# New slot positions and a shared f16 split in a Mamba and mixture-of-experts layer on eight cores

## The chip, the cores and the metric

The kernel runs on all 8 NeuronCores of one Trainium2 chip, each with one of the 8 batch rows and the same weights. The cores don't exchange anything. The metric is the device time in microseconds of the slowest core.

## The reference, cut to what matters

For one batch row `x` has 1024 tokens of 256 features:

```
h   = layernorm(x) * (1 + ca) + sa
p   = h @ W_in + b_in;  x_ssm, x_gate = split(p)
xc  = silu(causal depthwise conv, 4 taps, of x_ssm)
dt  = softplus(xc @ W_dt + b_dt);  B, C = split(xc @ W_bc + b_bc)
for each of 16 states n:  h_n[t] = h_n[t-1] * exp(dt[t] * A_n) + dt[t] * xc[t] * B_n[t];  y[t] += h_n[t] * C_n[t]
a   = layernorm((y + xc * D) * silu(x_gate) @ W_out + b_out + h)
x   = x + ga * a
h2  = layernorm(x) * (1 + cb) + sb;  xn = layernorm(h2)
abel = gelu(xn @ aw1 + ab1) @ aw2 + ab2                 # 1024 hidden units
moe  = top 2 of 6 experts, each gelu(xn @ ew1 + eb1) @ ew2 + eb2   # 512 hidden units each
rot  = moe @ expm(G0) @ expm(G1) @ expm(G2) @ expm(G3)
out  = x + gb * (h2 + mix of abel and rot by a sigmoid gate)
```

## The kernel before

The 1024 tokens are cut into `NC` = 4 chunks of 256. The work of each engine is written out by hand as one loop over slots, from `SLOT0` to `SLOT1`; slot `16 c + n` does step n of the scan of chunk c, for n = 0 to 15, and the parts of the other stages that stand at this n. `at(slot)` (L185) says which chunk each stage has in a slot: `f` is the chunk whose front part (norm, input projection, conv, dt, B/C) is prepared one chunk ahead, `sc` the one being scanned, `b` the one behind it, whose output projection and norms are made, `m` and `q` the chunk and slot of the feed-forward part, which begins `FFN0` = 4 slots after `b`'s chunk starts, and `z` the chunk that is finished. Nothing is scheduled by a tool: the engines run their own instruction streams in order and meet at semaphores.

- Scan step g (VectorE, `step`): `u_bank` = dtx times a row of B that TensorE has spread over the partitions (L1340), two scans of 128x256 (L1346), and the product with C into one of `SUMS` = 3 places (L1352). GpSimd adds the product to `y` (L548). ScalarE makes the decays `exp(dt * A)` for the steps ahead (`decay`, L905), at most `RING` = 9 in store. `between()` is what VectorE does between the two scans of a step.
- Front of chunk f: transposes "t", projection "j", conv as taps on ScalarE (L909) and sums on GpSimd (L503), tanh (L1021), `silu` on VectorE (L1185), "d" and "bc" on TensorE, exp and ln on ScalarE, `dts` and `dtx` on GpSimd, and `split_bc` (L1192). Chunk 0's front runs ahead of the scan, in slots below 0.
- Back of chunk b: GpSimd multiplies `sg` by `y` (L528), TensorE projects ("o", L688), and VectorE does `back(b, 0)` to `back(b, 3)`: the sum `res` (L1206) with statistics, then two norms, then `xb` (L1237). Between two of them GpSimd makes the rstd (L470, L472). "x" transposes and ScalarE writes `xn` and `xnT` (L964); `input_low` (L1243) makes its low half.
- All f16 products are made from a high and a low half: gelu writes `full` in f32 and `hid` in f16, and `hidden_low` subtracts them (L492 on GpSimd, L1249 on VectorE). 16 half groups a chunk, at q = 0 to 3 and 8 to 11; `low_by_v` says whose a group is: VectorE's for the odd ones of the last chunk, else GpSimd's. At q = 4 to 7 and 12 to 15 the second matrices follow (L774, L778), which VectorE takes out of `ep` (L1256, L1265).
- One PSUM bank, `misc`, serves all small products; `MISC` is the list of its uses with slot and place in the slot (EARLY, AMID, LATE), and each use waits until the one ahead of it has been read.
- The weights of the feed-forward part come in 16 pieces of 512 KB through the two buffers `stg`: ScalarE scales one (L873) and rounds it to f16 (L875), GpSimd makes the low half (L560), and SyncE loads the next into the buffer. `PIECE_SLOTS` says in which slot each stands: two before slot 0, five in chunk 0, nine in chunk 1.
- The four matrix exponentials run as 56 rounds on TensorE (`FILL`), their PSUM results taken by ScalarE (L861) and VectorE; the rotation chain of four rounds (L626, taken at L868) stands in one slot, 18 (`CHAIN`).

## Time and profile before

| what | us |
|---|---|
| three runs: median (lowest to highest) | 546.76 (542.0 to 550.06) |
| profiled execution, own time | 543.55 |
| its span on the slowest core | 541.6 |
| spans of the eight cores | 527.4 to 541.6 |
| PE, DVE, ACT, POOL busy on that core | 384.5, 343.0, 309.7, 254.6 |

The profile names TensorE PE, VectorE DVE, ScalarE ACT and GpSimd POOL; PEld is TensorE's weight load. L12 is line 12 of the kernel. A group in a profile row is line, engine, operation, output<-inputs and their shapes. Matmuls overlap, so the durations of a group add up to more than the time it takes.

### The profile page before, as it was taken

The numbers are of one execution on the slowest core, as the hardware profiler recorded it, in microseconds if no ns is written. First come the engines' busy times: TensorE is split into PE (matmuls) and PEld (weight loads), VectorE is DVE, ScalarE is ACT, GpSimd is POOL, SyncE is SP. The second block draws the span as 40 slices with busy tenths as digits, with TensorE's granted clock in tenths as the row PEclk, the third lists the DMA queues.
The fourth block names the chain that finished last, engine by engine and source line by source line (L and its number), as shares of the span: only waits on it lengthen the run. The fifth ranks groups of instructions, "written<-read, shape, count | busy, mean of one in ns | idle before, by whom it ended". The sixth has DMA issues, their size and how long they took to land. (4 is left out here: it accounts for less than half of the span.)

```text
span 541.6 us, 7260 instructions; the slowest of 8 cores (527.4 to 541.6 us)
## 1 busy us (share of the span) xinstructions
PE 384.5 (71%) x2416; PEld 301.6 (56%) x2416; DVE 343.0 (63%) x603; ACT 309.7 (57%) x708; POOL 254.6 (47%) x245
## 2 busy tenths in 40 slices
PE   3187757877866773877664856977597777798992
PEld 3166546656754552665552645766475566576781
DVE  2168999525749364679637769696899693634231
ACT  1247535658683375889933858678166545085631
POOL 2032226415554348549963387378347458133111
PEclk9999977978886668788968888798788898799997
DMA  7873001101111011012100000000000000000000
GB/s 169 199 198 63 17 0 41 39 1 39 39 40 39 0 41 36 3 40 79 39 2 0 1 0 21 1 1 1 1 1 1 21 2 1 1 1 20 1 1 19
DMA packets 21824, 16.51 MB, mean 30 GB/s; under 512 B 9622, under 2 KB 18972, under 8 KB 21788
## 3 DMA queue, kind: packets, MB, share of 16 engines
q1 hardware_dynamic: 19340, 13.96, 9.7%
q10 hardware_dynamic: 2448, 2.10, 1.3%
q8 instruction: 19, 0.31, 0.3%
q14 instruction: 17, 0.14, 0.1%
HBM read 15.00 MB, written 1.05 MB: 30 GB/s over the span
## 5 line engine op out<-in xcount | busy, mean ns | idle before, releaser
L548 POOL TENSOR_TENSOR y<-y,ring 128x512 f32<-128x512 f32 x64 | 82.4, 1287 | 76.1 <-DVE ring L1352 76.1
L754 PE MATMUL hp<-xn,w1h 128*128 128x256 f16 x512 | 91.0, 287 | 15.1 <-ACT hid L1006 9.4
L492 POOL TENSOR_TENSOR hid<-full,hid 128x512 f16<-128x512 f32 x56 | 65.3, 1170 | 60.1 <-ACT hid L1006 60.1
L1005 ACT ACTIVATE full<-hp,b 128x256 f32<-128x256 f32 x128 | 61.3, 479 | 28.8 <-PE hp L754 26.5
L1346 DVE TENSOR_TENSOR_SCAN ring<-ring,state,u_bank 128x256 f32<-128x256 f32 x96 | 66.9, 733 | 4.4
L754 PEld LDWEIGHTS hp<-xn,w1h 128*128 128x128 f16 x512 | 50.6, 104 | 31.4 <-ACT hid L1006 16.6
L905 ACT ACTIVATE ring<-dts,neg_a 128x256 f32<-128x256 f32 x128 | 55.1, 499 | 14.0 <-issue 12.2
L1006 ACT ACTIVATE hid<-hp,b 128x256 f16<-128x256 f32 x128 | 61.8, 483 | 0.0
L1340 DVE TENSOR_TENSOR u_bank<-dtx,bc_bank 128x512 f32<-128x512 f32 x64 | 43.9, 686 | 21.7 <-PE bc_bank L639 21.7
L774 PE MATMUL ep<-weh,hid 128*128 128x256 f16 x192 | 48.7, 290 | 8.2 <-DVE na L1265 8.2
L754 PE MATMUL hp<-xn,w1l 128*128 128x256 f16 x256 | 52.3, 288 | 0.0
L612 PE MATMUL hp<-hid 128*128 128x256 f32 x128 | 38.7, 462 | 14.8 <-ACT hid L861 8.2
L774 PE MATMUL ep<-wel,hid 128*128 128x256 f16 x192 | 48.5, 289 | 0.0
L1352 DVE TENSOR_TENSOR ring<-ring,bc_bank 128x512 f32<-128x512 f32 x64 | 43.9, 686 | 2.2
L612 PEld LDWEIGHTS hp<-hid 128*128 128x128 f32 x128 | 29.0, 234 | 22.0 <-ACT hid L861 9.1
L639 PE MATMUL bc_bank<-bcs,sel 128*128 128x256 bf16 x128 | 26.2, 290 | 21.0 <-DVE ring L1352 20.9
L1265 DVE SCALAR_TENSOR_TENSOR na<-ep,wE,na 128x256 f32<-128x256 f32 x48 | 22.6, 477 | 22.9 <-PE ep L778 22.8
L560 POOL TENSOR_TENSOR w1l<-stg,w1h 128x1024 f16<-128x1024 f32 x8 | 17.0, 2127 | 42.5 <-ACT w1h L875 42.5
L778 PE MATMUL ep<-weh,hid 128*128 128x256 f16 x192 | 31.1, 288 | 0.0
L754 PEld LDWEIGHTS hp<-xn,w1l 128*128 128x128 f16 x256 | 26.4, 103 | 4.2
L639 PEld LDWEIGHTS bc_bank<-bcs,sel 128*128 128x128 bf16 x128 | 11.8, 104 | 29.4 <-DVE ring L1352 25.2
L774 PEld LDWEIGHTS ep<-weh,hid 128*128 128x128 f16 x192 | 20.0, 104 | 13.5 <-DVE na L1265 10.1
(239 smaller groups left out, 824.2 us busy)
## 6 DMA issues: line engine op xcount, KB each, us to landing
stg<-in_L_ffn_ew_dram SPq DMA_DIRECT2D x12, 512.0 KB, 3.6
stg<-in_L_ffn_aw_dram SPq DMA_DIRECT2D x4, 512.0 KB, 8.1
xr<-in_L_attn_x_dram SPq DMA_DIRECT2D x4, 256.0 KB, 7.4
ring<-in_L_wmod_dram SPq DMA_DIRECT2D x1, 1024.0 KB, 9.5
out_dram<-nr SPq DMA_DIRECT2D x4, 256.0 KB, 2.1
ring<-in_L_wmod_dram SPq DMA_DIRECT2D x1, 512.0 KB, 7.4
ring<-in_L_attn_W_in_dram SPq DMA_DIRECT2D x1, 512.0 KB, 8.2
hid<-in_L_ffn_gens_dram ACTq DMA_DIRECT2D x2, 256.0 KB, 7.9
```

Of the source, the lines that this page charges most:

```text
L492: G.tensor_tensor(hidl[:, j % 4, mm, :], full[:, p % FULL, :, :], hidh[:, j % 4, mm, :], ALU.subtract).then_inc(s_hlo_p, 1)
L548: G.tensor_tensor(y[:, sc % 2, :, :], y[:, sc % 2, :, :], product(i), ALU.add).then_inc(s_y, 1)
L612: last = M(ex_bank[i][:, mm * D:(mm + 1) * D], xm(i, lhsT)[:, k, mm * P:(mm + 1) * P], xm(i, rhs)[:, k, :], start=(k == 0), stop=(k == KD ...
L639: last = M(bc_bank[g % 2][:, j * CH:(j + 1) * CH], sel[:, j * NS + n:j * NS + n + 1].to_broadcast([P, P]), bcs[:, c % 2, :], start=True, s ...
L754: last = M(o, wpart[:, k, ms], xpart[:, k, :], start=(i == 0), stop=(i == 5))
L774: M(bank, hs(hidh, kk), wpart[:, w0 + kk, :], start=(kk == 0 and wpart is hi_w), stop=False)
L905: A(place(g)[:, k, :], dts[:, c % 2, k, :], ACT.Exp, scale=neg_a[:, k, n:n + 1]).then_inc(s_dA, 1)
L1005: A(full[:, p % FULL, tile, :], src, ACT.Gelu, bias=b1[:, h:h + 1], scale=1.0 / WS)
L1006: last = A(hidh[:, j % 4, 2 * half + tile, :], src, ACT.Gelu, bias=b1[:, h:h + 1], scale=1.0 / WS)
L1340: V_.tensor_tensor(two(u_bank), dtx[:, c % 2, :, :], bank[:, 0:CH].unsqueeze(1).to_broadcast([P, KD, CH]), ALU.mult).then_inc(s_dbx, 1)
L1346: V_.tensor_tensor_scan(p[:, k, :], p[:, k, :], u_bank[:, k * CH:(k + 1) * CH], 0.0 if c == 0 else state[:, n, k:k + 1], ALU.mult, ALU.add ...
L1352: V_.tensor_tensor(product(g), p, bank[:, CH:2 * CH].unsqueeze(1).to_broadcast([P, KD, CH]), ALU.mult).then_inc(s_hc, 1)
```

## The change

The tables that place work in slots get new numbers, and a few operations go to another place in the slot or another engine; no operation of the layer is added or removed, but for two table loads of ScalarE.

- The feed-forward part starts 6 slots after the chunk border instead of 4; the loop ends three slots later.
- Back: "o" goes from n = 0 LATE to n = 1 AMID; the four phases of `back`, at n = 1, 1, 2, 3 before (the first and third between two scans, the others outside), stand one a slot at n = 2 to 5, all between the two scans of the step. "x" and "logits" follow two slots later, and GpSimd's `res` and `xr` ops go from n = 4 to n = 14.
- Front: "t" and "j" go LATE in their slots, the second tap group and the tanh one place later, silu from n = 6 to 7, "d" and "bc" from 7 to 9, exp and ln from 8 to 10, `split_bc` from 8 to 11, `dts` and `dtx` to 11 and 12, the gate "g" from 9 to 12.
- Decays are made at n = 2 to 5 and 11 to 13 instead of 0 to 3 and 8 to 11.
- 14 of the 16 weight pieces stand in chunk 0, none in chunk 1; the exponential rounds thin out to 2 or 3 a slot and reach into slots 16 and 17; the rotation rounds stand in slots 18 to 21, one each.
- In chunks 0 to 2 VectorE makes the f16 low halves of the second eight half groups.

```diff
-    FFN0 = 4
-    SLOT0, SLOT1 = -NS, NS * (NC + 1) + FFN0 + 4
+    FFN0 = 6
+    SLOT0, SLOT1 = -NS, NS * (NC + 1) + FFN0 + 5
...
-            MISC += [(s0, LATE, "o", c, s_res, c + 1), (s0 + 3, AMID, "x", c, s_xn, 4 * c + 4),
...
+            MISC += [(s0 + 1, AMID, "o", c, s_res, c + 1), (s0 + 5, LATE, "x", c, s_xn, 4 * c + 4),
...
-        FILL, CHAIN = {}, {NS + 2: range(NROT)}
+        FILL, CHAIN = {}, {NS + 2 + j: (j,) for j in range(NROT)}
...
-                + [(slot, 3) for slot in range(NS)]:
+                + [(slot, 3 if slot % 3 else 2) for slot in range(NS + 2)]:
...
         def low_by_v(m, p):
-            return m == NC - 1 and p % 2 == 1
+            return p % 2 == 1 if m == NC - 1 else p >= PAIRS // 2
...
-        PIECE_SLOTS = [-7, -6, 3, 6, 9, 12, 15, 17, 19, 21, 23, 25, 26, 28, 29, 31]
+        PIECE_SLOTS = [-4, -3] + list(range(1, 9)) + list(range(10, NS))
...
+            steps = {2: (4, 5), 3: (6, 7), 4: (8, 9), 5: (10, 11), 11: (12, 13, 14), 12: (15, 16, 17), 13: (18, 19)}
+            return [NS * c + g for g in steps.get(n, ()) if NS * c + g < STEPS]
...
                     G.tensor_tensor(sg[:], sg[:], y[:, b % 2, :, :], ALU.mult).then_inc(s_y2, 1)
+                if n == 1 and b is not None:
...
-                if n == 4 and b is not None:
+                if n == 14 and b is not None:
...
                 def between():
-                    if b is not None and n == 1:
-                        back(b, 0)
-                    if b is not None and n == 2:
-                        back(b, 2)
+                    if b is not None and 2 <= n < 6:
+                        back(b, n - 2)
+                    if m is not None and q == 0:
+                        input_low(m)
...
-                    if n == 6:
+                    if n == 7:
                         silu(f)
-                    if n == 8:
+                    if n == (11 if f else 10):
                         split_bc(f)
```

VectorE at the border of chunks 1 and 2, before. `na` is a feed-forward result taken, `u_bank`, `ring` and `ring` are the three parts of a scan step, `res` the projection's sum:

```order
L1352 TENSOR_TENSOR ring<-ring,bc_bank 128x512
L1265 SCALAR_TENSOR_TENSOR na<-ep,wE,na 128x256 x2
L1340 TENSOR_TENSOR u_bank<-dtx,bc_bank 128x512
L1346 SCALAR_TENSOR_TENSOR ring<-ring,state,u_bank 128x256
L1206 TENSOR_TENSOR res<-misc,b_out_bc 128x512
L1061 BN_STATS st_b<-res 128x6 x2
L1064 BN_AGGR mv_b<-st_b 128x2 x2
L1346 SCALAR_TENSOR_TENSOR ring<-ring,state,u_bank 128x256
L1352 TENSOR_TENSOR ring<-ring,bc_bank 128x512
L1265 SCALAR_TENSOR_TENSOR na<-ep,wE,na 128x256
L1213 SCALAR_TENSOR_TENSOR res<-res,mv_b,rows 128x256 x2
```

And in the changed kernel, from the same border (`hid<-full,hid` is the low half of a hidden group):

```order
L1352 TENSOR_TENSOR ring<-ring,bc_bank 128x512
L1246 TENSOR_TENSOR hid<-full,hid 128x512 x2
L1340 TENSOR_TENSOR u_bank<-dtx,bc_bank 128x512
L1346 SCALAR_TENSOR_TENSOR ring<-ring,state,u_bank 128x256 x2
L1352 TENSOR_TENSOR ring<-ring,bc_bank 128x512
L1246 TENSOR_TENSOR hid<-full,hid 128x512 x2
L1340 TENSOR_TENSOR u_bank<-dtx,bc_bank 128x512
L1346 SCALAR_TENSOR_TENSOR ring<-ring,state,u_bank 128x256
L1203 TENSOR_TENSOR res<-misc,b_out_bc 128x512
L1058 BN_STATS st_b<-res 128x6 x2
L1061 BN_AGGR mv_b<-st_b 128x2 x2
L1346 SCALAR_TENSOR_TENSOR ring<-ring,state,u_bank 128x256
```

`res` moved from the second slot of the chunk into the third, four low halves stand ahead of it, and the next phase is no longer in the same slot.

GpSimd at the same border, before (`y<-y,ring` is the add of a scan step, `wel<-stg,weh` the low half of a weight piece, `sg<-sg,y` what the projection needs):

```order
L548 TENSOR_TENSOR y<-y,ring 128x512
L492 TENSOR_TENSOR hid<-full,hid 128x512 x2
L548 TENSOR_TENSOR y<-y,ring 128x512
L492 TENSOR_TENSOR hid<-full,hid 128x512
L560 TENSOR_TENSOR wel<-stg,weh 128x1024
L528 TENSOR_TENSOR sg<-sg,y 128x512
L532 TENSOR_TENSOR xr<-xr,rows 128x512
L548 TENSOR_TENSOR y<-y,ring 128x512
```

In the changed kernel:

```order
L544 TENSOR_TENSOR y<-y,ring 128x512
L509 TENSOR_TENSOR y<-xc,d_skip 128x512
L544 TENSOR_TENSOR y<-y,ring 128x512
L566 TENSOR_TENSOR res<-res,rows 128x512
L568 TENSOR_TENSOR xr<-xr,res 128x512
L544 TENSOR_TENSOR y<-y,ring 128x512
L523 TENSOR_TENSOR sg<-sg,y 128x512
L544 TENSOR_TENSOR y<-y,ring 128x512
L528 TENSOR_TENSOR xr<-xr,rows 128x512
L544 TENSOR_TENSOR y<-y,ring 128x512
```

The low halves and the weight piece are gone from between the last adds and `sg`, and two ops of the back part stand two slots ahead of it instead.

ScalarE in slots 3 and 4 of chunk 0, before (`exq`, `nr`, `hid` from `ep` or `hp` are exponential results taken, `stg` and `w1h` a weight piece, `sg` and `th` from `xs` conv taps, `ring<-dts` decays):

```order
L909 ACTIVATE th<-xs,conv_w 128x256 x2
L909 ACTIVATE sg<-xs,conv_w 128x256 x2
L905 ACTIVATE ring<-dts,neg_a 128x256 x2
L861 ACTIVATE exq<-ep 128x512
L861 ACTIVATE nr<-ep 128x512
L873 ACTIVATE stg<-stg 128x1024
L875 ACTIVATE w1h<-stg 128x2x512
L905 ACTIVATE ring<-dts,neg_a 128x256 x2
L909 ACTIVATE th<-xs,conv_w 128x256 x2
```

In the changed kernel:

```order
L905 ACTIVATE th<-xs,conv_w 128x256 x2
L857 ACTIVATE hid<-hp 128x512
L857 ACTIVATE exq<-ep 128x512
L857 ACTIVATE nr<-ep 128x512
L869 ACTIVATE stg<-stg 128x1024
L871 ACTIVATE w1h<-stg 128x2x512
L905 ACTIVATE sg<-xs,conv_w 128x256 x2
L901 ACTIVATE ring<-dts,neg_a 128x256 x2
L869 ACTIVATE stg<-stg 128x1024
L871 ACTIVATE w1h<-stg 128x2x512
L905 ACTIVATE th<-xs,conv_w 128x256 x2
```

There are weight pieces in both slots where one had one, and the last tap group stands behind the second.

## Rows read from the trace of the kernel before

**Rows 1.** Busy time in five stretches, slowest core; its first line names the columns.

```profile
core 2: us, PE busy (x) PEld busy (x) DVE busy (x) ACT busy (x) POOL busy (x), PEclk, DMA share, GB/s
...
57.00:154.60 97.60, 73.30 (x347) 59.02 (x345) 69.72 (x108) 57.20 (x118) 39.24 (x30) 0.86 0.07 22
154.60:263.90 109.30, 73.58 (x417) 54.95 (x418) 72.07 (x119) 77.74 (x175) 66.33 (x55) 0.77 0.13 39
263.90:369.60 105.70, 73.36 (x522) 57.80 (x521) 73.81 (x127) 67.38 (x168) 64.45 (x58) 0.85 0.01 3
369.60:452.00 82.40, 63.83 (x469) 49.92 (x468) 67.43 (x119) 46.26 (x115) 47.52 (x44) 0.88 0.01 4
452.00:477.00 25.00, 17.60 (x113) 13.43 (x112) 11.37 (x32) 4.72 (x11) 8.97 (x12) 0.80 0.00 1
```

**Rows 2.** Timeline of VectorE: start, duration, group; three products of the scan.

```profile
366.84 0.69 DVE L1352 TENSOR_TENSOR ring<-ring,bc_bank 128x512 f32<-128x512 f32 x1
...
369.64 0.69 DVE L1352 TENSOR_TENSOR ring<-ring,bc_bank 128x512 f32<-128x512 f32 x1
...
380.18 0.69 DVE L1352 TENSOR_TENSOR ring<-ring,bc_bank 128x512 f32<-128x512 f32 x1
```

**Rows 3.** Timeline of VectorE; in brackets the idle time before, and its releaser.

```profile
163.11 0.69 DVE L1206 TENSOR_TENSOR res<-misc,b_out_bc 128x512 f32<-128x512 f32 x1 [6.40 <-PE misc L692]
...
193.38 0.69 DVE L1243 TENSOR_TENSOR xn<-xnT,xn 128x512 f16<-128x512 f32 x1 [9.24 <-ACT xnT L964]
...
215.74 0.69 DVE L1185 SCALAR_TENSOR_TENSOR xc<-th,xc 128x512 f32<-128x512 f32 x1 [6.87 <-ACT th L1021]
...
226.04 0.76 DVE L1192 CAST bcs<-bcf 128x256 bf16<-128x256 f32 x1 [4.01 <-ACT bcf L949]
...
279.96 0.69 DVE L1206 TENSOR_TENSOR res<-misc,b_out_bc 128x512 f32<-128x512 f32 x1 [10.32 <-PE misc L692]
...
322.21 0.69 DVE L1185 SCALAR_TENSOR_TENSOR xc<-th,xc 128x512 f32<-128x512 f32 x1 [4.79 <-ACT th L1021]
...
377.76 0.69 DVE L1206 TENSOR_TENSOR res<-misc,b_out_bc 128x512 f32<-128x512 f32 x1 [4.34 <-PE misc L692]
```

**Rows 4.** List of waits: in total us, how many, the longest.

```profile
DVE xb L1237 <- POOL rs_b L472: 7.9, 4, 3.4
```

**Rows 5.** Timeline of GpSimd and TensorE at the border of chunks 1 and 2.

```profile
269.39 1.26 POOL L548 TENSOR_TENSOR y<-y,ring 128x512 f32<-128x512 f32 x1
...
273.81 1.26 POOL L528 TENSOR_TENSOR sg<-sg,y 128x512 f32<-128x512 f32 x1
...
275.22 1.19 PE L688 MATMUL misc<-w_out,sg 128*128 128x256 f32 x2 [7.53 <-POOL sg L528]
```

**Rows 6.** Timeline of ScalarE, first rotation round that it waits for.

```profile
175.47 0.66 ACT L868 ACTIVATE rot<-ep 128x257 f32<-128x257 f32 x2 [3.95 <-PE ep L626]
```

**Rows 7.** Groups by line and shape: busy us, mean ns, idle before them.

```profile
L754 PE MATMUL hp<-xn,w1h 128*128 128x256 f16 x512 | 91.0, 287 | 15.1 <-ACT hid L1006 9.4 <-ACT xnT L964 5.4
...
L560 POOL TENSOR_TENSOR w1l<-stg,w1h 128x1024 f16<-128x1024 f32 x8 | 17.0, 2127 | 42.5 <-ACT w1h L875 42.5
...
L873 ACT ACTIVATE stg<-stg 128x1024 f32<-128x1024 f32 x14 | 14.9, 1061 | 0.0
...
L875 ACT ACTIVATE w1h<-stg 128x1024 f16<-128x1024 f32 x8 | 8.5, 1057 | 0.3
...
L1249 DVE TENSOR_TENSOR hid<-full,hid 128x512 f16<-128x512 f32 x8 | 5.5, 692 | 17.6 <-ACT hid L1006 17.6
```

**Rows 8.** Timeline of GpSimd and VectorE, one op beside GpSimd and alone.

```profile
308.03 1.19 POOL L492 TENSOR_TENSOR hid<-full,hid 128x512 f16<-128x512 f32 x1 [6.96 <-ACT hid L1006]
...
308.12 1.19 DVE L1294 TENSOR_TENSOR rk<-lg 128x72 f32<-128x72 f32 x1
...
480.30 0.22 DVE L1294 TENSOR_TENSOR rk<-lg 128x72 f32<-128x72 f32 x1
```

**Rows 9.** Loads of the weight staging tile, us from issue to landing.

```profile
DMA to landing us min/median/max: 3.2/3.7/12.5
```

More of the change, by code:

```diff
@@ L518, in _ @@
                 ff = chunk(slot // NS + 2)
-                if slot == -9:
+                if slot == -8:
                     mod_rows()
@@ L522, in _ @@
                     rstd(mv_f, rs_f, s_f_stat, 4, s_f_rstd, 0)
-                if n == 12 and ff is not None:
+                if n == 13 and ff is not None:
                     rstd(mv_f, rs_f, s_f_stat, 4 * ff + 4, s_f_rstd, 2 * ff)
@@ L548, in _ @@
                     G.tensor_tensor(y[:, sc % 2, :, :], y[:, sc % 2, :, :], product(i), ALU.add).then_inc(s_y, 1)
-                if n == 2 and f is not None and f > 0:
+                if n == 3 and f is not None and f > 0:
                     g.wait_ge(s_h1, 2 * f + 2)
@@ L560, in _ @@
                     G.tensor_tensor(lo_w, stage(pj), hi_w, ALU.subtract).then_inc(s_lo, 1)
-                if (n == 11 and f is not None):
+                if n == 13 and f is not None:
                     y_start(f)
@@ L572, in _ @@
                     G.tensor_tensor(xr[:, b, :, :], xr[:, b, :, :], res[:], ALU.add).then_inc(s_base, 1)
-                if z is not None and q == 3:
+                if z is not None and q == 4:
                     g.wait_ge(s_mix, 3 * z + 3)
@@ L1015, in _ @@
                     A(wE[:], lg[:], ACT.Exp).then_inc(s_rexp, 1)
+                if n == 4 and f is not None and f > 0:
+                    tap(2, sg)
                 if n == 5 and f is not None and f > 0:
@@ L1018, in _ @@
                     tap(3, th)
[L1019 to L1022 removed]
+                if n == 10 and f is not None:
                     act.wait_ge(s_d_raw, 4 * f + 4)
@@ L1030, in _ @@
                     decay(g)
-                if n == 8 and f is not None:
+                if n == 10 and f is not None:
                     act.wait_ge(s_sp, 2 * f + 1)
@@ L1035, in _ @@
                 smalls(slot, AMID)
-                if n == 10 and sc is not None:
+                if n == 6 and f is not None:
+                    act.wait_ge(s_cv, conv_done(f))
+                    A(th[:], xc[:], ACT.Tanh).then_inc(s_th, 1)
+                if n == 12 and sc is not None:
                     act.wait_ge(s_gv, 2 * sc + 2)
@@ L1048, in _ @@
                     load_table(ACT.Exp)
-                if slot >= NS and n in (3, 11) and not (n == 11 and m is None) and slot < SLOT1 - 8:
+                if slot >= NS and n in (5, 13) and not (n == 13 and m is None) and slot != STEPS + 5 and slot < SLOT1 - 8:
                     load_table(ACT.Gelu)
@@ L1163, in setup @@
                         .then_inc(s_aw, 1)
-                if slot == -9:
+                if slot == -8:
                     v.wait_ge(s_par_a, 2)
@@ L1278, in feed_forward_after @@
             def feed_forward_after(m, q):
+                j = hidden_at(m, q)
+                if j is not None and low_by_v(m, 2 * j):
+                    hidden_low(m, 2 * j)
                 for o, half in outputs_at(m, q):
@@ L1373, in _ @@
                 if f is not None:
[L1374 removed]
+                    if n == 3 and f == 0:
                         v.wait_ge(s_h1, 2)
```

59 lines of the change are left out of this document (20 added, 39 removed).

## The prediction

> **What bounds the kernel now.** I read the page's busy shares first. No engine is full: the reader sees TensorE 71%, VectorE 63%, ScalarE 57% and GpSimd 47%. So waits between engines set the time, and the question is which engine's waits. The step of the scan is a strict chain on VectorE, and chunk c+1 can't start before chunk c ends, so I cut the execution at the scan's chunk borders [rows 1]. The four scanned chunks take 97.6, 109.3, 105.7 and 82.4 us, and VectorE is busy in 69.7, 72.1, 73.8 and 67.4 us of them: 112 of 395 us are VectorE's idle time on the chain. Where it has nothing but scan steps to do, one product follows another after 2.80 us [rows 2], so 16 steps want 45 us; the rest is what the other stages put between.
>
> Then the timeline of VectorE with its waits [rows 3]. In chunks 1 and 2 the large ones come at the same places: the output projection's sum `res` waits 6.40, 10.32 and 4.34 us (chunks 1 to 3), `xn` 9.24, `xc` for its tanh 6.87 and 4.79, the cast of `bcf` 4.01. The list of waits adds `xb` behind the norm's rstd, 7.9 us in four waits [rows 4]. The other VectorE waits are for PSUM results of the feed-forward part and keep their neighbours.
>
> **Part 1: `back` one slot later, one phase a slot.** Before, VectorE reached `res` in the middle of the second slot of a chunk, while TensorE could start the projection only once GpSimd had multiplied `sg` by `y`: the last `y` add starts at 269.39, `sg` at 273.81, and TensorE began the projection at 275.22, having waited 7.53 us [rows 5]. Between the add and `sg` GpSimd had a hidden-layer split and a weight split of 2.13 us. Now `res` stands one slot later, that weight split is in chunk 0, and the two hidden splits of each of these slots are VectorE's. From the last product GpSimd needs two ops of 1.26 us, and TensorE about 4.7 us (275.22 to the 279.96 at which `res` starts): 7.2 us. VectorE now has two whole slots and half of a third in between, at least 2.5 x 2.80 + 5 splits x 0.69 = 10.5 us. All three waits go: 6.40 + 10.32 + 4.34 = 21.1 us. What is late next is the norm's rstd; with a slot between every two phases I count 6.6 of the 7.9 us gone too [rows 4]. Bounds for this part: 0 (the projection is late by a slot as well) to 29.0.
>
> **Part 2: conv, dt and B/C chains longer.** silu moves from n = 6 to 7, the B/C split from 8 to 11, and GpSimd's two `xr`/`res` ops leave n = 4, where the conv sums stand, for n = 14. The tanh waits of 6.87 and 4.79 are 11.7 us; one slot of at least 2.80 us for each, and the GpSimd ops gone, cover all but about 1: 10.7 us. The B/C wait of 4.01 us has three slots instead of one: 4.0 us. Bounds: 5.6 (one bare slot for each of the two) to 15.7.
>
> **Part 3: `xn`.** The four rounds of the rotation chain stood in one slot (18) and held ScalarE, each with a wait of 3.95 us and copies of 0.66 [rows 6], 4.61 us a round, 18.4 in all; the conv input and `xn` were queued behind them. Now one round stands in each of slots 18 to 21, beside the steps' decays, the chunk's transposes and taps. The total on ScalarE stays, but it overlaps the norm chain on VectorE. The wait was 9.24 us; I keep 6.2 and count 3.0 as gone (bounds: all 9.24 gone, or 18.4 in its place).
>
> **Part 4: half of the low-half splits of chunks 0 to 2 on VectorE.** 8 splits a chunk, 24 in all: 4 of them fall behind the last scan step, 20 between steps. One costs VectorE 0.692 us by its row of the last chunk [rows 7], so 20 x 0.692 = 13.8 us straight on the chain. Beside that row there is a warning. The same 128x72 op of VectorE, with two SBUF inputs, took 0.22 us alone and 1.19 us when it began inside a GpSimd op (308.03 to 309.22, and it ended at 309.31) [rows 8]: it waited the 0.97 us. The splits have two SBUF inputs, and the `y` add starts on GpSimd when a product ends. The first split of a slot starts with the product's end, ahead of GpSimd; the second finds the add under way. So I charge 0.97, say 1.0, to one of each pair: 10 us. Bounds 0 and 20 x 1.26 = 25.2 (each waits for a whole `y` add). What GpSimd gives up shortens part 1's chain and is counted there.
>
> The Trainium skill has this as a rule (GPSIMD Engine Reference, Specifications): GpSimd's SBUF interfaces are shared with VectorE, and contention comes with VectorE instructions that have two SBUF inputs. By that rule the splits moved to VectorE are the exposed kind; the trace agrees, with 0.22 against 1.19 us. By a reading without it the sum would be 10 us lower.
>
> **Part 5: 14 instead of 5 weight pieces in chunk 0.** A piece costs ScalarE 1.061 + 1.057 us and GpSimd 2.127 [rows 7]. Nine more make 19.1 us on each, where they had 57.2 and 39.2 busy of 97.6 [rows 1]; six of 48 exponential units leave the chunk. Loads don't set the pace while a slot takes 6 us: median 3.7 us to landing [rows 9], with two buffers. Bounds: 0 (ScalarE works while TensorE multiplies) to 9 x (2.118 + 2.127) = 38.2 us (all in series). I take 5, near the lower end: in slots 4 and 5 the conv sums now stand behind a weight split on GpSimd, and ScalarE waits for them, 2 x 2.13 and a little. In chunk 1 the same 19 us leave; that opens no more than parts 1 to 3 count.
>
> **Part 6: the end.** Two more feed-forward slots (48 matmuls) of chunk 2 fall behind the last scan step. The group of 512 such matmuls was busy 91.0 us [rows 7], 0.178 each, 8.5 us; TensorE was idle 25.0 - 17.6 = 7.4 us in the stretch 452 to 477 [rows 1], where the norm chain of the last chunk runs. I take +1 (bounds -2, since a table load goes, to +8.5).
>
> **Sum.** -21.1 - 6.6 - 10.7 - 4.0 - 3.0 + 13.8 + 10 + 5 + 1 = -15.6 us. The profiled execution took 543.55 us (span 541.6 and 1.95 around it), so 528.0 us. The runs shown have their median at 546.76, 3.2 above that execution; I keep the sum and widen the upper end.
>
> **The rivals.**
> - *The relief is larger.* The shared inputs cost nothing (-10), chunk 0 hides its pieces (-5), the end too (-1): 512. For it: busy times are far from full everywhere. Against: rows 8.
> - *Every split pays the shared inputs.* 25.2 instead of 10: 543. For it: GpSimd has a `y` add in each slot and may still be in it at the next pair. Against: it is idle about half of these slots.
> - *ScalarE holds slots 18 to 21.* The 18.4 us of chain rounds stay ahead of `xn`: the wait is 18.4, not 6.2: 540. For it: taps and decays stand in the same slots. Against: VectorE has a norm phase in each of them as well.
> - *Slower: chunk 0 becomes a chain of pieces.* Scaling, rounding and split of a piece, 4.25 us, lie between ScalarE's copies that TensorE's exponential rounds wait for. If all nine are in series: 528.0 - 5 + 38.2 = 561. It decides from the point where 20.6 of the 38.2 us are in series, five pieces of nine. For it: GpSimd waited 42.5 us in chunks 0 and 1 for the rounding [rows 7], so the engines do run in lockstep there. Against: ScalarE has 40 us idle in that chunk.
>
> **How the numbers follow.** Forecast 0.46, larger relief 0.20, shared inputs 0.10, ScalarE 0.12, slower by chunk 0 0.12. A measurement of this kernel tells about 2% from no change: on the profiled scale faster means under 532.7. Of the forecast 0.42 lies there and 0.04 above; with the larger relief 0.62 faster. Same: 0.04 + 0.10 + 0.12 = 0.26. Slower: 0.12. The range runs from 507 (5 below the larger relief) to 546 (over the two middle rivals); what is left out is mostly the slower case and the far end of the relief.
>
> **What would show it.** Right: `res` waits under 1 us in chunks 1 to 3 and the second slot of chunk 3, 10.5 us from product to product (369.64 to 380.18) [rows 2], takes under 6; the tanh and B/C waits are gone; the splits on VectorE show two lengths, 0.69 and about 1.7; chunks 1 and 2 take about 92 and 98 us, chunk 0 about 103. Wrong: chunk 0 over 118 us (the slower rival); all splits near 0.69 (larger relief) or near 1.9; an `xn` wait over 12 us in chunk 1; or a new VectorE wait at n = 2 to 5 or n = 14 to 1 as long as those that went.

## The result and the profile after

The changed kernel takes 504.5 us (median of four executions, 503.17 to 519.95), the kernel before 546.49 beside it; the ratio is 0.919, 95% interval 0.913 to 0.924. That is 42 us faster. The forecast was 528.0, the range 507 to 546: the time lies 2.5 us below its low end. The profiled execution took 504.9 us with a span of 503.3.

The page of the changed kernel, the busy time of each engine, and the windows at the scan's chunk borders, slowest core, as in [rows 1]:

```profile
PE 386.3 (77%) x2416; PEld 303.8 (60%) x2416; DVE 357.9 (71%) x627; ACT 305.8 (61%) x704; POOL 237.0 (47%) x221
```

```profile
57.03:149.95 92.92, 73.42 (x315) 58.31 (x315) 68.30 (x105) 70.78 (x130) 57.69 (x39) 0.73 0.22 69
149.95:236.26 86.31, 67.84 (x437) 53.55 (x436) 70.80 (x124) 63.63 (x159) 52.51 (x47) 0.85 0.00 1
236.26:323.34 87.08, 68.85 (x505) 54.24 (x503) 78.36 (x135) 64.56 (x165) 51.72 (x44) 0.90 0.01 4
323.34:410.72 87.38, 70.20 (x470) 53.26 (x470) 71.88 (x123) 45.26 (x113) 39.19 (x34) 0.82 0.01 4
```

These borders are the products of the scan's steps; [rows 1] cut some 4 us more, before the first product and behind the last. From product to product the kernel before had 95.9, 109.4, 105.7 and 80.1 us (58.66 to 449.73), so chunk 0 gave 3.0 us, chunk 1 23.1, chunk 2 18.6, and chunk 3 took 7.3 back. VectorE's work in the four grew to 289.3 us of 353.7, and its idle time fell from the 112 us of [rows 1] to 64. The list of VectorE's waits tells which ones went (total us, how many, longest):

```profile
DVE hid L1246 <- ACT hid L1001: 26.9, 11, 4.4
DVE u_bank L1340 <- PE bc_bank L635: 20.1, 7, 7.2
DVE na L1262 <- PE ep L774: 13.7, 14, 2.5
DVE lg L1287 <- PE misc L700: 10.0, 4, 3.8
DVE xc L1182 <- ACT th L1032: 4.1, 2, 3.6
DVE bcs L1189 <- ACT bcf L944: 3.9, 1, 3.9
DVE xn L1240 <- ACT xnT L959: 3.2, 3, 1.9
DVE res L1203 <- PE misc L688: 1.3, 1, 1.3
DVE xb L1234 <- POOL rs_b L467: 0.3, 1, 0.3
```

`res` waits 1.3 us in all where three waits alone were 21.1 [rows 3], `xb` 0.3 instead of 7.9 [rows 4], `xn` 3.2 where one wait was 9.24. The longest name is `hid`: VectorE's splits wait for ScalarE's gelu. Of its 26.9 us 22.5 lie in the tail, behind the last scan step, where the kernel before had 17.6; only 4.4 us stand between scan steps. The timeline at the border of chunks 2 and 3 answers to [rows 2]:

```profile
318.26 0.69 DVE L1352 TENSOR_TENSOR ring<-ring,bc_bank 128x512 f32<-128x512 f32 x1
318.86 2.36 DVE L1246 TENSOR_TENSOR hid<-full,hid 128x512 f16<-128x512 f32 x2
321.14 0.68 DVE L1340 TENSOR_TENSOR u_bank<-dtx,bc_bank 128x512 f32<-128x512 f32 x1
323.34 0.69 DVE L1352 TENSOR_TENSOR ring<-ring,bc_bank 128x512 f32<-128x512 f32 x1
...
328.41 0.69 DVE L1352 TENSOR_TENSOR ring<-ring,bc_bank 128x512 f32<-128x512 f32 x1
```

Slots that took 2.80 us take 5.08 with a pair of splits in them (2.80 + 2.36 less an overlap), and the one that took 10.5 us is 5.07. That alone says little, since `res` and its statistics have left this slot for the next; its second to fifth slot together took 30.8 us before and take 26.1.

The slowest core is not a typical one. Chunk 3 took 87.4 us on it and 77.6 to 79.3 on the seven others. The windows of two places show most of it: the eighth slot of the chunk and, further on, its 13th and 14th together (core 2, then core 0 at the same places in its chunk):

```profile
358.88:366.46 7.58, 7.58 (x45) 6.41 (x43) 5.32 (x8) 3.71 (x10) 2.94 (x3) 0.60 0.01 2
386.26:400.56 14.30, 14.30 (x85) 10.44 (x82) 6.65 (x12) 5.43 (x11) 2.54 (x3) 0.67 0.06 19
```

```profile
348.29:352.30 4.01, 4.01 (x40) 3.73 (x39) 3.30 (x8) 3.01 (x9) 1.92 (x2) 1.00 0.02 4
372.85:382.86 10.01, 10.01 (x85) 8.32 (x82) 6.66 (x11) 5.44 (x11) 2.54 (x3) 0.98 0.08 27
```

The same 85 matmuls take 14.30 us at a granted clock of 0.67 and 10.01 at 0.98; the two places make 7.9 of the 9.7 us between the cores. Inside them core 2 has stretches at 0.50, the lower level of 1.2 GHz (385 to 395 us, for one). TensorE had little work just ahead of that stretch on both cores (busy 1.65 of 5 us from 380 on core 2, 0.69 of 5 from 365 on core 0); why the full clock comes back later on one of them stays open. The experiments are therefore read in two ways: by their time, and by the stages, as the median over the eight cores of the time from border to border:

| us | chunk 0 | 1 | 2 | 3 | tail | span |
|---|---|---|---|---|---|---|
| before | 94.5 | 104.8 | 105.7 | 80.0 | 91.5 | 535.5 |
| after | 92.4 | 86.1 | 86.0 | 79.3 | 92.9 | 492.1 |

Over the cores' medians the gain is 43.4 us, close to the 42 of the time. In two experiments (the one with both chains undone, and the one with more table loads) most executions had the cores of one die at a lower clock; there the stages are what counts.

### The profile page after: what moved, and what is told of

The parts are those of the page before. It is cut to its first block and busy times, and to the rows that moved or that the text cites. A ratio compares the mean times of both kernels' runs of the same rounds, so it can differ in the third digit from the quotient of the medians.

```text
span 503.3 us, 7292 instructions; the slowest of 8 cores (488.2 to 503.3 us)
## 1 busy us (share of the span) xinstructions
PE 386.3 (77%) x2416; PEld 303.8 (60%) x2416; DVE 357.9 (71%) x627; ACT 305.8 (61%) x704; POOL 237.0 (47%) x221
## 5 line engine op out<-in xcount | busy, mean ns | idle before, releaser
L544 POOL TENSOR_TENSOR y<-y,ring 128x512 f32<-128x512 f32 x64 | 85.8, 1341 | 61.6 <-DVE ring L1352 61.5
L750 PE MATMUL hp<-xn,w1h 128*128 128x256 f16 x512 | 93.0, 293 | 10.6 <-issue 7.4
L750 PEld LDWEIGHTS hp<-xn,w1h 128*128 128x128 f16 x512 | 51.3, 105 | 26.1 <-issue 8.5
L487 POOL TENSOR_TENSOR hid<-full,hid 128x512 f16<-128x512 f32 x32 | 38.1, 1195 | 61.4 <-ACT hid L1001 61.4
L635 PE MATMUL bc_bank<-bcs,sel 128*128 128x256 bf16 x128 | 28.1, 306 | 30.4 <-DVE ring L1352 29.8
L1246 DVE TENSOR_TENSOR hid<-full,hid 128x512 f16<-128x512 f32 x32 | 31.5, 1008 | 26.9 <-ACT hid L1001 26.9
L608 PE MATMUL hp<-hid 128*128 128x256 f32 x128 | 40.1, 475 | 8.5 <-ACT hid L857 7.3
L608 PEld LDWEIGHTS hp<-hid 128*128 128x128 f32 x128 | 30.2, 243 | 17.1 <-ACT hid L857 9.8
L635 PEld LDWEIGHTS bc_bank<-bcs,sel 128*128 128x128 bf16 x128 | 12.2, 107 | 39.5 <-DVE ring L1352 30.4
L1262 DVE SCALAR_TENSOR_TENSOR na<-ep,wE,na 128x256 f32<-128x256 f32 x48 | 22.0, 477 | 13.8 <-PE ep L774 13.7
```

What stands on the lines that cost most here:

```text
L487: G.tensor_tensor(hidl[:, j % 4, mm, :], full[:, p % FULL, :, :], hidh[:, j % 4, mm, :], ALU.subtract).then_inc(s_hlo_p, 1)
L544: G.tensor_tensor(y[:, sc % 2, :, :], y[:, sc % 2, :, :], product(i), ALU.add).then_inc(s_y, 1)
L608: last = M(ex_bank[i][:, mm * D:(mm + 1) * D], xm(i, lhsT)[:, k, mm * P:(mm + 1) * P], xm(i, rhs)[:, k, :], start=(k == 0), stop=(k == KD ...
L635: last = M(bc_bank[g % 2][:, j * CH:(j + 1) * CH], sel[:, j * NS + n:j * NS + n + 1].to_broadcast([P, P]), bcs[:, c % 2, :], start=True, s ...
L750: last = M(o, wpart[:, k, ms], xpart[:, k, :], start=(i == 0), stop=(i == 5))
```

## The experiments

Each undoes one part of the change in the changed kernel, unless it says otherwise. In the order in which they ran.

**VectorE's splits, all back on GpSimd in chunks 0 to 2.**

```diff
-            return p % 2 == 1 if m == NC - 1 else p >= PAIRS // 2
+            return m == NC - 1 and p % 2 == 1
```

> The changed kernel, with the low halves of chunks 0 to 2 all on GpSimd again. Theory A (the shared inputs and 0.69 us a split lie on VectorE's chain, and GpSimd has room): chunk 3 gets back most of its 7 us and the kernel ends 5 to 15 us below the changed one, 490 to 500. Rival B (GpSimd's queue at the chunk border is what delayed the projection, and the splits on VectorE are what cleared it): res waits 3 us or more again in chunks 1 to 3, and the kernel ends 5 to 15 us above the changed one, 510 to 520.

Measured: 494.9 us (491.58 to 496.57), ratio to before 0.910 (0.902 to 0.919), 9.6 us under the changed kernel; chunks 90.3, 83.8, 80.6, 80.0, tail 96.7. The splits are a loss, but of 10 us, not of 24. Chunks 0 to 2 are 9.8 us shorter without them and the tail 3.9 longer, so the median span falls by only 4.5 us; the time falls further, as no core has the long chunk 3 of the changed kernel's slowest (82.4 us at most). The waits show what the splits had given in return: without them `res` waits 17.0 us, 11.8 of it in the tail. `hid` waits 8.8 us less.

```profile
DVE hid L1246 <- ACT hid L1001: 18.1, 7, 3.9
DVE res L1203 <- PE misc L688: 17.0, 4, 11.8
```

**The weight pieces spread over chunks 0 and 1 again**, and, second, **the new piece slots alone in the kernel before.**

```diff
-        PIECE_SLOTS = [-4, -3] + list(range(1, 9)) + list(range(10, NS))
+        PIECE_SLOTS = [-4, -3, 3, 6, 9, 12, 15, 17, 19, 21, 23, 25, 26, 28, 29, 31]
```

> The changed kernel with its weight pieces spread as before (two ahead of slot 0, five in chunk 0, nine in chunk 1). Theory A (what was gained are the waits of the norm and conv chains, and the pieces cost or give little): 500 to 508, chunk 0 some 3 us shorter, chunk 1 some 3 us longer. Rival B (clearing chunk 1's GpSimd and ScalarE queues was the gain there): chunk 1 is 10 us or more longer than its 86 us, the kernel at 512 to 520. The prediction's term for the nine pieces in chunk 0 was +5 us; by it chunk 0 falls from 93 to 88 us here.

> The kernel before with 14 pieces in chunk 0 and nothing else changed. Theory A: chunk 0 longer by 0 to 5 us, chunk 1 shorter by 5 to 8 us, since the sg add stands behind one weight split less and less work lies in ScalarE's queue ahead of xn: 540 to 546. Rival B: chunk 1 shorter by 15 us or more, 525 to 532.

Measured: 504.5 us (503.57 to 512.24), no difference in the time; chunk 0 81.7 (10.7 less), chunk 1 102.2 (16.1 more), 5.4 us more in the two, and the median span is 498.5 against 492.1. In the kernel before: 546.5 us, ratio 1.004 (0.992 to 1.015); chunk 0 7.8 us more, chunks 1 and 2 3.4 and 5.8 less. Moving pieces moves time from one chunk to the other. The forecast had counted the loss in chunk 0 and nothing back in chunk 1.

Where chunk 1's time goes, the windows say. Between its borders VectorE runs the same 124 instructions in both kernels, and is busy 82.88 us with the pieces there (core 2) against the 70.80 shown above for the changed kernel: 12.1 of the 15.9 us (8.3 on core 1). A tiny operation that begins inside GpSimd's split of a weight piece ends with it, 2.09 us instead of 0.17; first with the pieces in chunk 1, last the changed kernel:

```profile
136.49:238.70 102.21, 69.01 (x424) 52.95 (x423) 82.88 (x124) 78.75 (x173) 69.06 (x55) 0.82 0.12 42
```

```profile
198.98 2.12 POOL L556 TENSOR_TENSOR w1l<-stg,w1h 128x1024 f16<-128x1024 f32 x1 [1.87 <-ACT w1h L871]
199.04 2.09 DVE L1309 SCALAR_TENSOR_TENSOR wE<-rsum,wE 128x12 f32<-128x12 f32 x1 [5.14 <-ACT wE L1010]
```

```profile
206.34 0.17 DVE L1309 SCALAR_TENSOR_TENSOR wE<-rsum,wE 128x12 f32<-128x12 f32 x1 [3.10 <-ACT wE L1010]
```

So the effect of [rows 8], which the prediction charged to the splits alone, makes half to three quarters of what chunk 1 gets back.

**The back part one slot earlier**: "o" at n = 0, the `back` phases and the rstd as before.

```diff
-            MISC += [(s0 + 1, AMID, "o", c, s_res, c + 1), (s0 + 5, LATE, "x", c, s_xn, 4 * c + 4),
+            MISC += [(s0, LATE, "o", c, s_res, c + 1), (s0 + 5, LATE, "x", c, s_xn, 4 * c + 4),
...
-                    if b is not None and 2 <= n < 6:
-                        back(b, n - 2)
+                    if b is not None and n in (1, 2):
+                        back(b, 2 * n - 2)
```

> The changed kernel with the output projection, GpSimd's add into xr and the four back phases at the slots of before (projection at the end of the chunk's first slot, phases 0 and 1 in its second, 2 in the third, 3 in the fourth), all else as changed. Theory A (a later place of res is what took the waits of 6 to 10 us away): res waits 3 to 5 us in each of three chunks and the rstd waits return, 515 to 525. Rival B (the shorter GpSimd queue alone would have done): res waits under 1.5 us, and the kernel ends within 4 us of the changed one.

Measured: 529.9 us (524.01 to 533.45), ratio 0.970 (0.958 to 0.982), 25.4 us over the changed kernel; chunks 1, 2, 3 and tail 12.2, 4.1, 5.4 and 5.0 more. The waits come back in part:

```profile
DVE res L1202 <- PE misc L687: 8.7, 2, 6.8
DVE xn L1239 <- ACT xnT L958: 7.0, 3, 3.5
DVE xb L1233 <- POOL rs_b L467: 5.7, 4, 2.3
```

The sum is near the forecast's 27.7, the make-up is not. `res` waits once in the scan, 6.8 us in chunk 1, and 1.9 in the tail; theory A had 3 to 5 us in each of three chunks, and before they were 6.40, 10.32 and 4.34. Over the changed kernel `res`, `xn` and `xb` wait 7.4, 3.8 and 5.4 us more, 16.6 in all, where 27.7 had been forecast of `res` and `xb` alone. The rest of the old `res` waits stays away even with the early slot, which fits GpSimd's shorter queue: in the kernel before, the wait of 10.32 us falls to 5.63 when only the pieces are moved. The 5.4 us of chunk 3 are the long chunk 3 again, here on six of eight cores; on the other two it takes 79.4 and 79.5 us, as in the changed kernel.

**The front chain of chunks 1 to 3 at its old slots**, then **that and the back part together.**

```diff
-                     (s0 + 9, EARLY, "d", c, s_d_raw, 4 * c + 4), (s0 + 9, LATE, "bc", c, s_bcf, c + 1)]
+                     (s0 + (9 if c == 0 else 7), EARLY, "d", c, s_d_raw, 4 * c + 4), (s0 + (9 if c == 0 else 7), LATE, "bc", c, s_bcf, c + 1)]
...
-                if n == 10 and f is not None:
+                if n == (8 if f else 10) and f is not None:
...
-                    if n == 7:
+                    if n == (6 if f else 7):
                         silu(f)
-                    if n == (11 if f else 10):
+                    if n == (8 if f else 10):
                         split_bc(f)
```

> The kernel after, with the front chain of chunks 1 to 3 (dt and B/C columns, exponential and logarithm, their sums, input step, silu, tanh, split of B/C) at the slots of the kernel before; the back chain stays late and VectorE's splits stay. My theory: the waits of silu and of the B/C copy, 21.9 us on VectorE before and 8.0 after, come back by some 10 to 14 us, so 504.5 + 12 = 516 us, in chunks 0 to 2 alone (4 us each). Rival 'nearly all of the gain that is not the back part's is a matter of the rotations and pieces': the front chain is worth 4 us at most, 505 to 508 us, and its waits only take the place of others.

> The kernel after, with both the back part one slot earlier (worth 25.4 us alone) and the front chain of chunks 1 to 3 at the slots of the kernel before. If the two parts relieve different slots they add up: 504.5 + 25 + 12 = 542 us, about the kernel before. Rival 'both relieve the same chain, each hides the other': the later back part makes the waits of the front chain shorter too, and the sum is well under the two, 530 to 535 us. A third: with both early the VectorE's queue meets a late ScalarE in slots 6 to 8 and the sum is over the kernel before, 550 us or more.

Measured: 530.0 us (526.79 to 531.58), 25.5 over the changed kernel, twice what I expected, and the waits of `xc` and `bcs` explain only half of it. ScalarE has six more table loads in the profile, since exponential and logarithm at slot 8 now stand between the gelus of slots 6 to 9: that does not exist in the kernel before, where the gelus are in slots 4 to 7. So this edit measures more than its part. With the back part too: 555.1 us (544.11 to 557.51), too wide to choose between 542 and 550; repeated below in a cleaner form.

**Only the last four of chunk 2's splits left to VectorE**, and **only the odd splits.**

```diff
-            return p % 2 == 1 if m == NC - 1 else p >= PAIRS // 2
+            return p % 2 == 1 if m == NC - 1 else m == NC - 2 and p >= 12
```

```diff
+            return p % 2 == 1 if m == NC - 1 else p >= PAIRS // 2 and p % 2 == 1
```

> The kernel after, with GpSimd doing the f16 splits of chunks 0 to 2 but for the last four of chunk 2, which VectorE keeps. With GpSimd doing all of them the time was 494.9 us, with one wait of 11.8 us of the res addition in the tail and a tail 3.8 us longer. Theory 'the tail's wait came of GpSimd's queue just before it, which these last splits lengthen': the tail is back at the 93 us of the kernel after and the time at 491 us, res waits under 3 us in all. Rival 'the wait comes of the gate product and has nothing to do with the last splits': 495 us as before, tail 96 to 97 us.

> The kernel after, with VectorE doing only the odd splits of the second half of each of chunks 0 to 2 (12 instead of 24), GpSimd the others. 24 on VectorE cost 9.6 us in time against none. If the price is per split: half, 499.7 us. Rival 'the dear one is the second of a pair, 1.68 against 0.68 us': taking the even one away changes what the other meets; if the one left takes 0.7 us, 12 x 0.7 = 8 us of VectorE's time instead of 24.5, so at least two thirds of the cost go, 498 us or less; if the one left takes 1.7 us, a third goes, 501 us.

Measured: 497.4 us (496.8 to 499.98), tail 97.5: the long `res` wait of the tail is gone (5.7 us in three waits in all) and the tail is as long as with it. My theory of the tail falls. In its place `hid` waits 29.5 us there (core 0), where the changed kernel has 22.5; why the tail is longer was not settled. The odd splits alone: 506.2 us (502.96 to 511.19). Twelve splits cost nearly as much as 24 (chunks 0 to 2 are 0.9 us shorter than with 24 and 8.9 longer than with none), and both theories fall. The group's rows point to the reason: a split is not dearer (1001 ns), but the wait for the gelu ahead of it is longer.

```profile
L1246 DVE TENSOR_TENSOR hid<-full,hid 128x512 f16<-128x512 f32 x20 | 20.0, 1001 | 37.3 <-ACT hid L1001 37.3
```

The same group in the changed kernel, 32 splits instead of 20, waits less:

```profile
L1246 DVE TENSOR_TENSOR hid<-full,hid 128x512 f16<-128x512 f32 x32 | 31.5, 1008 | 26.9 <-ACT hid L1001 26.9
```

Of the 10.4 us by which the wait is longer 5.3 lie in chunks 2 and 3 and the rest in the tail. Busy time and wait together are 57.3 us with 20 splits and 58.4 with 32. These rows fit the reading that VectorE pays for having to meet ScalarE's second gelu of the slot, for which the odd split alone is enough; no run tests it by itself.

**Only the dt and B/C products, tanh, silu and B/C split at their old slots; exponential and logarithm stay.**

```diff
-                if n == (8 if f else 10) and f is not None:
+                if n == 10 and f is not None:
```

(against the edit of the whole front chain)

> The kernel after, with only the products of dt and B/C, the tanh and silu of the convolution and the B/C split of chunks 1 to 3 at the slots of the kernel before; the exponential and logarithm stay at slot 10, so ScalarE's gelus (slots 6 to 9) are not interleaved with them. The whole front chain early cost 25.5 us, and its profile had 6 table loads of 1.283 us more than the kernel after (7.7 us, some of it on ScalarE in slots in which VectorE waits for ScalarE). Theory 'waits of silu and B/C come back, 12 to 14 us, the rest was tables and the exponential ahead of the gelus': 504.5 + 13 = 517 us. Rival 'it was all tables and the exponential ahead of the gelus': 505 to 508 us. Second rival 'it was all the products' and B/C's waits': 528 us or more.

Measured: 515.9 us (514.17 to 516.92), ratio 0.953 (0.946 to 0.960), 11.4 over the changed kernel, with chunk 0 3.2 us longer and chunk 2 9.3 (and chunk 3 6.6, long on all eight cores). The waits account for the first two: `bcs` 9.6 us and `xc` 2.7 us more than after. The forecast had it the other way round, 10.7 us for the tanh (`xc`) and 4.0 for B/C. The tanh waits of 6.87 and 4.79 us in chunks 1 and 2 do not come back; the 6.3 stand in chunk 0. What took them away is not in this edit: the conv taps and GpSimd's `res` and `xr` ops kept their new places.

```profile
DVE bcs L1192 <- ACT bcf L944: 13.5, 4, 5.4
DVE xc L1185 <- ACT th L1018: 6.8, 2, 6.3
```

**The splits on VectorE alone, in the kernel before.** The edit of `low_by_v` of the change, in the kernel before.

> The kernel before, with one thing changed: VectorE does the f16 splits of the second half of chunks 0 to 2 (24 of them), as the kernel after. Theory 'they cost 1.02 us each on VectorE, and GpSimd's relief gives some back': in the kernel after they cost 9.6 us; here, where VectorE waits more (37, 32 and 13 us idle in chunks 1 to 3), part of them falls into waits: 546.5 + 5 to 10 = 552 to 556 us. That number also closes the sum: both chains undone in the kernel after gave 555 us. Rival 'in the old order GpSimd's splits delayed what VectorE waits for, so moving them helps': 540 us or less.

Measured: 551.7 us (548.81 to 556.56), ratio 1.022 (1.009 to 1.034): 12 us by the ratio. Its timeline at the border of chunks 1 and 2 (core 4) shows cost and return side by side:

```profile
257.82 0.69 DVE L1355 TENSOR_TENSOR ring<-ring,bc_bank 128x512 f32<-128x512 f32 x1
262.89 0.69 DVE L1355 TENSOR_TENSOR ring<-ring,bc_bank 128x512 f32<-128x512 f32 x1
267.98 0.69 DVE L1355 TENSOR_TENSOR ring<-ring,bc_bank 128x512 f32<-128x512 f32 x1
276.48 0.69 DVE L1206 TENSOR_TENSOR res<-misc,b_out_bc 128x512 f32<-128x512 f32 x1 [5.59 <-PE misc L692]
```

The slots take 5.1 us instead of 2.8, and of the `res` wait, 10.28 us on the same core of the kernel before, 5.59 is left. By the medians chunks 0 to 2 are 14.1 us longer and the tail 3.0 shorter.

**Pieces between the two spreads, all splits on GpSimd**, and **the rotation's rounds all in slot 18.**

```diff
+        PIECE_SLOTS = [-4, -3, 1, 3, 5, 7, 8, 10, 12, 14, 16, 17, 18, 23, 24, 25]
```

```diff
-        FILL, CHAIN = {}, {NS + 2 + j: (j,) for j in range(NROT)}
+        FILL, CHAIN = {}, {NS + 2: range(NROT)}
```

> The kernel after, with all f16 splits of chunks 0 to 2 on GpSimd (494.9 us by that alone) and the 14 later weight pieces in slots 1, 3, 5, 7, 8, 10, 12, 14, 16, 17, 18, 23, 24, 25: nine in chunk 0 and six in chunk 1, between the two spreads tried, which gave the same time (11 us lost in chunk 0, 16 us won in chunk 1). If each piece costs about the same where it lies (0.8 to 1 us): 494.9, within 3. Rival 'one part of each chunk has room': chunk 0 shrinks by 5 us or more and chunk 1 grows by under 3, 490 us or less.

> The kernel after, with the four rounds of the rotation's last product in slot 18 together, as before, not in slots 18 to 21. If spreading them only cleared ScalarE's queue in one slot, in which VectorE had a wait for the back part: 2 us or less, 504 to 507 us. Rival 'ScalarE's four copies of 0.6 us in a row delay the x product's evacuation in chunk 1': 508 us or more, all of it in chunk 1.

Measured: the pieces in between 500.5 us (499.43 to 502.94), 5.6 worse than the splits on GpSimd alone: no room was found. The rotation rounds together: 510.8 us (504.87 to 520.29), ratio 0.940 (0.929 to 0.952), too wide by itself to tell from 0.919; but the stages show where it lies, chunk 1 with 91.5 us instead of 86.1, and the timeline of core 4 has the wait. It is not `xn`, as the forecast had it, but the next step's row of B, which stands behind the rounds on TensorE:

```profile
170.82 0.70 DVE L1340 TENSOR_TENSOR u_bank<-dtx,bc_bank 128x512 f32<-128x512 f32 x1 [8.92 <-PE bc_bank L635]
```

**Table loads by themselves**, and **back part and products together.**

```diff
                 if j is not None:
+                    if n == 8 and f is not None:
+                        load_table(ACT.Exp)
                     gelus(m, j, 0)
```

(and once more ahead of the second half; the second kernel has the edits of the back part and of the products and B/C split)

> The kernel after, with the exponential's table loaded ahead of each half of the gelus in slots 24 and 40, so that each half has to load the gelu table again: 8 table loads of 1.283 us more, 10.3 us of ScalarE, half in chunk 1, half in chunk 2. The whole front chain early cost 25.5 us against 11.4 with exponential and logarithm left behind the gelus; the 14 us between had 6 such loads, 7.7 us. Theory 'ScalarE's time there is VectorE's wait one for one': +8 to +10 us, 513 to 515 us, and the waits of the splits for the gelus longer by that. Rival 'ScalarE has room there, the 14 us came of the exponential standing ahead of the gelus': +3 us or less, 508 us.

> The kernel after, with the back part one slot earlier (+25.4 us alone) and the products of dt and B/C, tanh, silu and B/C split of chunks 1 to 3 at their old slots (+11.4 us alone). The pair of back part and whole front chain gave 555 us, but with the cores of one die at a lower clock in three of its four executions. If the parts add up: 504.5 + 36.8 = 541 us. If each hides the other: 532 us or less. If they hamper each other: 548 us or more.

Measured, table loads: 515.0 us (508.39 to 522.92), ratio 0.928, that of the changed kernel beside it. The stages tell more: chunks 1 and 2 took 90.0 and 92.0 us against 86.0 and 86.2, 9.8 us for 10.3 us of loads, and the median span is 503.8 against 493.5. In the time this is hidden, since none of these cores had the long chunk 3 that sets the changed kernel's slowest core. So the loads cost nearly one for one. In chunk 1 the wait stands at the router, whose exponential is behind them, as below; in chunk 2 a wait of 4.5 us for the gate `gt` is new.

```profile
DVE wE L1313 <- ACT wE L1010: 7.8, 1, 7.8
```

Of the 14 us between the whole front chain and its products, six loads are 7.7 us; the rest was not separated. Back part and products together: 539.1 us (537.09 to 551.45), 541 expected: the two add up.

**The splits on GpSimd a second time, and the changed kernel, on one chip.**

> The kernel after, with every f16 split of chunks 0 to 2 on GpSimd, a second time and with more rounds, beside the kernel after on the same chip. Theory 'the splits on VectorE cost what they take there, less the waits they fill': 492 to 497 us, 1.5 to 2% under the kernel after. Rival 'the first difference was one of chips and clocks': within 0.7% of it.

> The kernel after, unchanged, on the same chip as the three above: 502 to 507 us; ratio to the kernel before 0.92.

Measured: 495.4 us (493.92 to 496.97) and 508.2 us (506.18 to 511.37); ratios to before 0.903 (0.896 to 0.911) and 0.928 (0.921 to 0.935). The version with every split of chunks 0 to 2 on GpSimd is 12.8 us, 2.5%, faster than the changed kernel and the best found. By the median span it is 6.5 us faster (487.0 against 493.5): chunks 0 to 2 are 10.2 us shorter, the tail 6.1 longer. The rest of the 12.8 goes with the long chunk 3 (85.8 and 85.3 us), which two cores of the changed kernel have here and none of the other (80.5 at most).

**The exponential rounds three a slot again**, and **rounds, rotation and pieces all as before.**

```diff
-                + [(slot, 3 if slot % 3 else 2) for slot in range(NS + 2)]:
+                + [(slot, 3) for slot in range(NS)]:
```

> The kernel after, with the exponential rounds three in each of slots 0 to 13 again, instead of two or three up to slot 17. Theory 'the thinning is worth little': chunk 0 within 2 us, 503 to 508 us. Rival 'six rounds fewer are what hides the nine more weight pieces in chunk 0': chunk 0 longer by 5 us or more (six rounds of some 1.1 us on TensorE and ScalarE), 510 us or more.

> The kernel after, with the exponential rounds, the four rotation rounds in slot 18 and the weight pieces spread over chunks 0 and 1, all three as before; both chains and VectorE's splits stay as changed. Alone the pieces were worth 0, the rotation rounds 5 us (in chunk 1). Theory 'they add up': 504.5 + 5 = 508 to 512 us, chunk 0 about 82 us. Rival 'in chunk 1 pieces and rotation rounds meet and hold ScalarE together': 516 us or more, chunk 1 over 110 us. The same sum closes the account: the kernel before with the splits on VectorE (551.7) less back part 25, products and B/C split 11 and these 5 us leaves 3 to 10 us for the rest, the decays' slots and the feed-forward part's two slots.

The three rounds stand in slots 0 to 15, as in the kernel before, and not 0 to 13. Measured: 524.2 us (522.44 to 526.02), ratio 0.960 (0.954 to 0.965), 19.7 over the changed kernel. Chunk 0 takes 106.0 us instead of 92.4, chunk 1 3 more, and chunk 3 6.3 more, with the long chunk 3 on five cores instead of one. All three as before: 530.2 us (527.63 to 532.94), chunk 0 102.3, chunk 1 104.5. With the thinned rounds and the same old piece slots it was 504.5 and 81.7: the rounds are worth some 20 us in both. Chunk 0 also shows something that the change loses: with pieces and rounds as before it takes 102.3 us, and the kernel before took 94.5. Something else in the change costs 7.8 us there, which no run finds, and the thinned rounds first of all repay that. The waits of chunk 0 name the place, first with three rounds a slot, then in the changed kernel:

```profile
DVE u_bank L1340 <- PE bc_bank L635: 29.9, 8, 7.9
```

```profile
DVE u_bank L1340 <- PE bc_bank L635: 16.2, 5, 7.2
```

TensorE spreads B for the next step between the rounds, and VectorE waits for it: 13.7 us more. Of the other waits of that chunk `xin` grew by 1.1 us and `naT` by 0.8, and the tanh's 3.6 went.

## Why the prediction was wrong

| part | forecast | time, undone alone | chunks 0 to 2, medians |
|---|---|---|---|
| 1, back part and rstd | -27.7 | -25.4 | -15.6 |
| 2, tanh and B/C | -14.7 | -11.4 | -12.4 |
| 3, `xn` by the rotation rounds | -3.0 | -6.3, uncertain | -4.4 |
| 4, splits on VectorE | +23.8 | +9.6 and +12.8; +12 in the kernel before | +9.8 and +10.2; +14.1 |
| 5, pieces in chunk 0 | +5 | 0 | -5.3 |
| exponential rounds thinned | none | -19.7 | -17.5 |
| 6, the end | +1 | +0.7 in the profile | |

The last column leaves chunk 3 out, since its long form comes and goes from kernel to kernel and core to core. The prices in the time, with 11 for the splits, add up to -51 us, 9 more than the gain of 42; those of the last column, with 10, to -45, 5 more than the 40.4 that these chunks gained. Each is a price in the changed kernel, where the others are in place. The later decays and feed-forward part were not tried alone, and the 7.8 us that chunk 0 loses to something that no run finds are of the size of the gap.

The direction was right. Of the first two parts the sums were near, in part by luck: of the 27.7 us of `res` and `xb` waits 12.8 came back, and the tanh and B/C waits measured 2.7 and 9.6 us where 10.7 and 4.0 were forecast. Part 3 was worked out from a stretch of the profiled core at the lower clock: its rounds of 4.61 us hold eight matmuls of 3.80 us at a granted clock of 0.55; on core 4 these take 2.00 at 1.00. The `xn` wait of 9.24 us was 4.2 to 4.5 on six of the eight cores. And what came back with the rounds in one slot is a wait for the row of B, not for `xn`. Two steps failed that decide the number.

- **"20 x 0.692 = 13.8 us straight on the chain" and the 10 us of shared inputs.** The durations came as forecast: a pair takes 2.36 us, 0.68 and 1.68, and 0.69 and about 1.7 had been given for it. By the Trainium skill (GPSIMD Engine Reference, Specifications), VectorE instructions with two SBUF inputs are among those that contend with GpSimd; the trace agrees, in the splits' two lengths. What failed is that VectorE's time was taken for time on the chain. The slots with splits got 2.3 us longer each, but the borders behind them waited less: in the kernel before, 4.7 us of one `res` wait went. Of 24.7 us of work on VectorE (31.5 less the 6.8 of the last chunk's eight) 10 to 13 came through, and the odd splits suggest that part of that is the wait for the gelu and not work at all.
- **Part 5, "six of 48 exponential units leave the chunk" for nothing, and "in chunk 1 the same 19 us leave; that opens no more than parts 1 to 3 count".** Both are refuted. Nine more pieces cost 10.7 us in chunk 0 beside the thinned rounds (3.7 beside three a slot, 106.0 against 102.3), and 16.1 come back in chunk 1, half to three quarters of it as VectorE operations that take less time without GpSimd's weight splits beside them: the shared inputs again, which the forecast had priced for the splits and for nothing else. The thinned rounds save 13.6 us in chunk 0, since the spread of B stands behind them on TensorE. So chunk 0 took 92.9 us where about 103 was forecast, and chunk 1 86.3 where 92 was. [Rows 1] had TensorE with the longest busy time of that chunk; I looked at ScalarE and GpSimd, whose work the pieces are, and never priced a round on the queue that VectorE waits for. This term, put at nothing, is the largest single miss: 19.7 us in the time, 17.5 by the last column.

By the prediction's own signs: the `res` waits once, 1.3 us (under 1 forecast); the second slot of chunk 3 is 5.07 us (under 6 forecast), a sign that was bound to come, since `res` is no longer in it; the tanh and B/C waits are not all gone, 4.1 and 3.9 us are left, the long one of the tanh in chunk 0. Chunk 2 took 87 us where 98 was forecast, the largest miss: there the splits were charged in full.

The rivals: "the relief is larger", 512, came nearest, and for half of a wrong reason, since the shared inputs do cost VectorE their time; chunk 0 does not hide its pieces, the thinned rounds pay for them. "Every split pays" and "ScalarE holds slots 18 to 21" did not occur. The slower rival needed chunk 0 over 118 us: it took 92.9, and even with all three of its parts as before 102.3.

The range missed because its low end took the larger relief less 5. The 20 us that no part named lay outside every case.

## What to carry over

Work put on the engine that carries the chain is charged by what the next wait ends on, not by its duration: list the waits behind it first, and count only what exceeds them, then add what it must itself wait for. When a table of slots is changed, price each entry on the in-order queue that the chain's next operand comes through (here TensorE's spread of B between exponential rounds), those that thin out too: the entry that looked like filling was worth as much as any other part. Undo each part and compare its waits one by one with the forecast; a sum can agree while its terms do not. And when the metric is the slowest of eight cores, read the stages by their median as well; 10 us can hide behind one core's clock.
